# ScalarE's exponential ahead of the turned blocks in each quarter of an attention step

**Profiler page.** How to read it: one execution, slowest core, us unless ns; L and a number is a source line. 1 busy time by engine, 2 the same in 40 slices (tenths; PEclk the granted TensorE clock), 3 DMA queues, 4 the chain that set the end, 5 groups by cost and what they waited for, 6 DMA issues and landing times. The chain is left out here.

```text
span 3181.9 us, 53350 instructions
## 1 busy us (share of the span) xinstructions
PE 2769.3 (87%) x16338; PEld 2249.7 (71%) x16338; DVE 2099.8 (66%) x3886; ACT 1986.3 (62%) x4661; POOL 1373.9 (43%) x2173
## 2 busy tenths in 40 slices
PE   5799879899899879987989989986998989987998
PEld 3466557777777768876777777765777777776887
DVE  5444457777777756665777777765777777775666
ACT  3222158788788733336888878865887888873333
POOL 1456355555555212215555555525555555531221
PEclk9566679999999979997999999997999999997999
DMA  1000000000000011100000000000000000001110
GB/s 48 1 1 0 16 14 9 10 10 9 10 4 1 1 50 50 49 25 17 6 10 10 9 10 4 1 1 29 9 10 10 9 10 5 1 1 50 50 45 28
DMA packets 16234, 50.54 MB, mean 16 GB/s; under 512 B 2016, under 2 KB 4960, under 8 KB 15968
## 3 DMA queue, kind: packets, MB, share of 16 engines
q1 hardware_dynamic: 15968, 47.30, 4.5%
HBM read 46.25 MB, written 1.05 MB: 15 GB/s over the span
## 5 line engine op out<-in xcount | busy, mean ns | idle before, releaser
L561 DVE TENSOR_TENSOR pT_lo<-banks,pT_hi 128x512 fp32r<-128x512 f32 x864 | 575.0, 689 | 377.8 <-ACT pT_hi L503 370.0
L503 ACT ACTIVATE pT_hi<-banks 128x512 fp32r<-128x512 f32 x864 | 493.3, 598 | 268.5 <-PE banks L421 261.2
L525 DVE TENSOR_REDUCE nmax<-banks 128x1 f32<-128x768 f32 (+7 forms) x768 | 576.4, 751 | 124.5 <-PE banks L355 120.3
L421 PE MATMUL banks<-ident,prob 128*128 128x128 f32 x3456 | 517.6, 280 | 110.3 <-DVE pT_lo L561 92.5
L507 ACT ACTIVATE prob<-banks,nmax 128x768 f32<-128x768 f32 (+7 forms) x768 | 570.0, 742 | 68.6 <-DVE nmax L525 68.5
L353 PE MATMUL banks<-kT,qT 128*128 128x512 f32 (+3 forms) x2304 | 572.9, 357 | 45.6 <-ACT prob L507 37.5
L353 PEld LDWEIGHTS banks<-kT,qT 128*128 128x128 f32 x2304 | 412.7, 191 | 145.1 <-ACT prob L507 59.0
L421 PEld LDWEIGHTS banks<-ident,prob 128*128 128x128 f32 x3456 | 381.5, 141 | 183.3 <-DVE pT_lo L561 148.2
L433 PE MATMUL banks<-pT_hi,v 128*128 128x512 f32 x864 | 381.8, 442 | 0.0
L623 POOL TENSOR_TENSOR o_packed<-o_main,o_rest 128x256 f32<-128x256 f32 x192 | 141.2, 735 | 541.2 <-ACT o_rest L489 541.2
L436 PE MATMUL banks<-pT_lo,v 128*128 128x512 f32 x864 | 345.5, 400 | 5.1 <-DVE pT_lo L561 5.0
(11 more groups left out here) (194 smaller groups left out, 6079.7 us busy)
## 6 DMA issues: line engine op xcount, KB each, us to landing
w_raw<-in_experts SPq DMA_DIRECT2D x32, 768.0 KB, 4.2
wqkv_raw<-in_ffn_wqkv SPq DMA_DIRECT2D x16, 384.0 KB, 3.0
wo_raw<-in_ffn_wo SPq DMA_DIRECT2D x16, 256.0 KB, 2.7
wqkv_raw<-in_attn_wqkv SPq DMA_DIRECT2D x8, 384.0 KB, 3.0
wo_raw<-in_attn_wo SPq DMA_DIRECT2D x8, 256.0 KB, 2.6
mb_w_in<-in_w_in SPq DMA_DIRECT2D x1, 1344.0 KB, 7.8
x_res<-in_x SPq DMA_DIRECT2D x1, 1024.0 KB, 5.5
rope<-in_ffn_rope SPq DMA_DIRECT2D x2, 512.0 KB, 4.5
```

The source lines that it names most:

```text
L421: ins = pe.transpose(pt[b % 2][:, h * P:(h + 1) * P], prob[m % 2][:, h, j * P:(j + 1) * P], c.ident[:, :])
L503: a.activation(pT_hi[:, b % RING, :], pt[b % 2], ACT.Copy).then_inc(hi_done, 1)
L525: v.tensor_reduce(nmax[:, h:h + 1], s_of(h)[:, 0:(tile(n) + 1) * P], AX.X, ALU.max, negate=True).then_inc(max_done, 1)
L561: v.tensor_tensor(pT_lo[:, b % RING, :], pt[b % 2], pT_hi[:, b % RING, :].bitcast(F32), ALU.subtract).then_inc(lo_done, 1)
```

**Timings so far.**

| what | us |
|---|---|
| median of 3 runs | 3176.92 |
| the profiled execution: its own time | 3183.65 |
| the profiled execution: span of the trace | 3181.9 |
| TensorE matmul busy | 2769.3 (87%) |
| TensorE weight load busy | 2249.7 (71%) |
| VectorE busy | 2099.8 (66%) |
| ScalarE busy | 1986.3 (62%) |
| GpSimd busy | 1373.9 (43%) |
| mean granted TensorE clock | 0.929 of full speed |

**Computes.**

```python
q, k = _rope(q, k)                                   # 32 and 8 heads of 64
scores = jnp.einsum('bqhd,bkhd->bhqk', q, k) / np.float32(np.sqrt(HEAD_DIM))
causal = jnp.tril(jnp.ones((S, S), bool))
scores = jnp.where(causal[None, None], scores, jnp.float32(-1e+30))
attn = jax.nn.softmax(scores, -1)
o = jnp.einsum('bhqk,bkhd->bqhd', attn, v).reshape(B, S, NHEADS * HEAD_DIM)
x = x + o @ wo
```

**Change tried.** In ScalarE's program for a quarter the block that makes the exponential of head s of step n is moved from behind the loop that takes out the turned blocks of step n-1 to ahead of it. No other engine's program changes, and each instruction and each wait is as before.

```diff
@@ -494,6 +494,12 @@
                             a.activation(raw[m % 2][:, :], shared[:, 0:GW], ACT.Copy).then_inc(raw_done, 1)
+                        if real(n, it):
+                            width = (tile(n) + 1) * P
+                            a.wait_ge(max_done, at(max_done, n, s + 1, it))
+                            a.activation(prob[n % 2][:, s, 0:width], s_of(s)[:, 0:width], ACT.Exp,
+                                         bias=nmax[:, s:s + 1], scale=1.0,
+                                         accum_out=sums[:, n % 2, s:s + 1]).then_inc(exp_done, 1)
                         m, part = turning(n, s)
                         if real(m, it):
                             for b, j in blocks(m, part):
@@ -501,12 +507,6 @@
                                 if it is not None or b >= RING:
                                     a.wait_ge(pv_done, at_block(pv_done, b - RING, it))
                                 a.activation(pT_hi[:, b % RING, :], pt[b % 2], ACT.Copy).then_inc(hi_done, 1)
-                        if real(n, it):
-                            width = (tile(n) + 1) * P
-                            a.wait_ge(max_done, at(max_done, n, s + 1, it))
-                            a.activation(prob[n % 2][:, s, 0:width], s_of(s)[:, 0:width], ACT.Exp,
-                                         bias=nmax[:, s:s + 1], scale=1.0,
-                                         accum_out=sums[:, n % 2, s:s + 1]).then_inc(exp_done, 1)
                         if s == 3:
```

**Predicted.** No engine full; a ring over VectorE and ScalarE bounds attention. Terms 3.0, 6.6, 0.9 and 1.15 us make 11.6 a step against 10.6; 1.0 us more in 192 steps, about 195 us, gives 3370 us, range 3285 to 3460.

**Outcome.** Change in run time: +12.5%.

The changed kernel takes 3572.23 us (median of 4 runs, 3560.28 to 3583.65) against 3176.48 us before (4 runs): a ratio of 1.1249, 95% interval [1.1186, 1.1313]. The profiled execution took 3561.85 us with a span of 3560.1 us.

A forecast was written before the change was run, and what follows sets the result against it.

The forecast's parts named there:

- the ring: Attention quarters with a block: maximum, exponential, high part and low part run one after another, 0.75 + 0.74 + 0.60 + 0.69 = 2.78 us.
- TensorE's work would fit under it: Attention step: TensorE's work, 0.89 of 10.6 = 9.5 us, fits with slack under the 11.6 us forecast for a step.
- quarters without a block: Attention quarters where nothing is turned: the exponential stays beside the next maximum.
- the sum for one step: Average attention step: 3.0, 6.6, 0.9 and 1.15 us, together 11.6 against 10.6 before, so 1.0 us more.
- the four maxima: VectorE's row maxima in one average attention step, counted as 3.0 us.
- the exponential, high part and low part of each quarter with a block: In 3.25 quarters of an average step, each adding 2.03 us, together 6.6 us.
- the further blocks: Average attention step: 1.25 more turned blocks at 0.69 us each, counted as 0.9 us.
- VectorE's split of q and k: Average attention step: 0.86 + 0.29 us on VectorE, counted as 1.15 us.
- VectorE's normalising and adding in the last quarter: Comes onto the chain in quarters without a block; set against the overlap of records, so nothing added to the sum.
- an overlap of records of about 0.1 us: Records overlap by about 0.1 us; set against VectorE's normalising and adding of the last quarter.
- the rival: Exponential fills ScalarE's 68.6 us (in 560) wait for turned blocks; about 40 us saved, 3137 us; faster by over 1%: 0.05.

**Why the prediction was right in kind and wrong in size.**

**The main cause.** An attention step has four quarters, one for each query head, and in most of them a block of the probabilities of the step before is turned: TensorE transposes it, ScalarE copies it out rounded (the high part), and VectorE makes the rest (the low part). With the exponential ahead of the turned block, four instructions that ran in two overlapping pairs run one after another: VectorE's maximum, ScalarE's exponential, ScalarE's high part, VectorE's low part, and then the next maximum, which makes a ring over two engines. In one quarter of the widest tile the distance from maximum to maximum went from 2.04 to 3.67 us, with gaps of 0.04 and 0.03 us at the two hand-overs from engine to engine. VectorE's wait for high parts rose from 370 to 861 us and ScalarE's for maxima from 69 to 652 us. The runs that show the maximum on the chain in the new order alone: with the maximum cut to 128 columns the changed kernel fell by 177 us (ratio to before 1.1249 to 1.0651), and the kernel before, with the same cut, did not move (0.9989 [0.9964, 1.0014]). That the ring closes by VectorE's order, low part and then next maximum, and not through TensorE's scores, is read from the trace alone: the maxima waited 67 us in all for scores, and 120 us before. The Trainium skill, "Trainium Architecture — The Big Picture", section "Inside one NeuronCore", says that each engine has its own instruction stream and that they meet only through semaphores; this case's traces agree so far, since nothing but the place of one instruction in one stream changed, the mean durations of the four, read in the second attention, stayed within 1%, and 396 us came of the waits between the streams.

**Held: the direction, the ring, and that TensorE's work would fit under it.** The forecast was slower by over 1% with a chance of 0.90, for the reason that those four would run as one ring wherever a block is turned. In quarters without a block the length stayed or fell (third quarter 1.58 and 1.56 us, last quarter 1.85 and 1.58), as forecast. TensorE waited for exponentials ahead of its scores 2.0 us in 600 (6.6 in 560 before), and its busy share fell from 0.89 to 0.81.

**Failed: the sum for one step, 11.6 us where 12.6 were measured; so 1.0 us was added in place of 1.9, and 3370 us were forecast for 3572.** The sum had the four maxima, the exponential, high part and low part of each quarter with a block, the further blocks, and VectorE's split of q and k. The start, 10.6 us a step, was right (10.67 in the middle steps). The forecast took all else on ScalarE as hidden, without naming it. What was missing:

- ScalarE's copies at the head of a step (high part of the output, then q and k, 1.4 us) stand between the last high part of one step and the first exponential of the next. They have only a low part and a maximum to hide behind, and where the maximum is narrow or no block is turned, they do not fit. The mean gap from the end of the maximum to the exponential there was 0.65 us, and 0.03 to 0.09 in the other quarters. With ScalarE's two q copies left out it was 0.15, and the kernel took 3469.74 us, 102 less, which is 0.53 a step. This was the largest term.
- VectorE's normalising and adding in the last quarter, 0.66 us from start to start, is on the chain where that quarter has no block, 57 of the 153 steps read (51 of each attention): 0.25 us a step by that count. The forecast named it and set it against an overlap of records of about 0.1 us. No run isolates this.
- In the last quarter the high part still waited for TensorE's turned block: from the start of the exponential 0.91 us, where its own length is 0.61. That is 0.3 us in 96 of 153 steps, 0.2 a step, from the trace alone.

With 11.6 these make 12.7, a little over what was measured; the first is measured by a run, the other two are counts from the trace.

**Part of the rival was true.** The strongest way to a faster kernel was said to be that the exponential fills ScalarE's wait for TensorE's turned block. It does, and that wait fell from 261 to 42 us. But the faster kernel that was to follow did not come with it. With the new order in the last quarter alone, where that wait lay, the kernel took 3155.97 us, 1.1% less than before (0.9893 [0.986, 0.9927]). Its trace has only 13 us less in the attentions, and how much of the rest is the order and how much a higher granted clock (0.933 to 0.938 in three of four executions) is open. In the other three quarters that wait was under 2 us in all, so there was nothing to fill. With the new order in all four, the first three quarters grew by 0.32, 1.06 and 0.56 us in the mean, and the last shrank by 0.03. The forecast, which weighed this gain as one for all quarters alike, did not tell them apart.

**Not shown.** Two attempts to open the ring by other orders (the maxima a quarter ahead, 3536.80 us; scores and maxima a quarter ahead, 3534.35 us) each ran into a new circle of waits through TensorE, 862 us of VectorE's waits for scores in the first and 411 us of TensorE's for exponentials in the second. So it stays open whether some order of the other engines would make the new place of the exponential free everywhere. TensorE's granted clock in the attentions fell from 0.98 to 0.96 of full speed in the stretches read; no run isolates it, and TensorE had slack.

**What to carry to other kernels.**

When an instruction changes its place in one engine's order, write down for one round who waits for whom, and look for a closed path over two engines; its length is the sum of its members however idle each engine is, and side work between two members belongs in the sum. Do it for each kind of round (here quarters with and without a block, and the last one apart): the same move cost nothing and may have gained up to 1.1% in the quarter where the engine had a wait to fill, and lost 12.5% when made in all. To show that an instruction is on the path, shorten that one alone in both kernels.

**What the runs showed that was not expected.**

Busy shares did not point at the limit. In the changed kernel TensorE has the largest share of matmul time in the attentions (0.81) and VectorE is the least busy of the three (0.60), but it was a cut in VectorE's work that gave 177 us. The Trainium skill, "Perfetto Trace Analysis", section "Identifying the Most-Contended Engine", says to find the engine with the highest occupancy and to improve that one first, and to judge TensorE not by matmul time but by its weight loads and by how much of its peak it reaches. Of the shares read here ScalarE's 0.68 is then the highest, ahead of TensorE's weight load with 0.65; the share of the peak was not worked out. The runs agree in part: 0.75 us a step less on ScalarE (its q copies left out) gave 102 us. But 1.9 us a step less on VectorE, the least busy, gave 177 us, and the same cut in the kernel before, where VectorE was busier (0.70), gave nothing (0.9989). There the measurement decides: the share did not tell whether a cut would pay.

Both attempts to open the ring of waits ended in another of nearly the same length: with the maxima a quarter ahead the kernel took 3536.80 us and with the scores ahead as well 3534.35, where the ring itself gave 3572.23.
